# A two-layer transformer block on eight cores: feed-forward pieces and join of the last stage placed around single states, two projections placed in the first attention slots

## The diff under test

Of the first half's four projections the last two leave the beginning and go into half slots 0 and 1, with their copies, and use PSUM banks 6 and 7 in place of 0 to 3; the first mixing (`mixed0`) goes to half slot 1 and the hidden product of the first feed-forward with its followers two half slots later. In the last stage `b_y`, `b_zy` and `b_w` are cut in halves with one state between each, the four groups of `b_ffn_out` go behind the join, most of them into the state loop of half 1, and the residual add, the clamps, the query path, the spreads and the order of the closing reads are moved with them. In half 0 the spread of the join is ScalarE's whole; in half 1 it stays shared.

```diff
@@ -432,11 +432,21 @@
             return 4 + h if s else 6
-        QUAD = {"k0": 1, "relu0": 2, "er0": 3, "turn1": 5, "turned1": 6, "v2_0": 9, "fo0": 9, "eg1": 10, "values1": 7,
+        QUAD = {"k0": 3, "relu0": 4, "er0": 5, "mixed0": 1, "turn1": 5, "turned1": 6, "v2_0": 9, "fo0": 9, "eg1": 10, "values1": 7,
                 "values1b": 14, "mixed1": 13, "sign": 14, "alpha": 14, "G1": 13, "ramp": 16, "k1": 19, "relu1": 20, "er1": 21,
                 "v2_1": 22, "fo1": 23}
         PROJECT_AT = (25, 27, 29, 31)
+
+        FIRST_PROJECT_AT = (0, 1)
+
+
+        def first_projection(half, pair):
+            return half == 0 and pair >= 2
+
+
+        def projection_bank(half, pair):
+            return 6 if half or first_projection(half, pair) else 2 * (pair % 2)
         BINARISED_AT = (33, 35)
...
@@ -830,7 +840,7 @@
             def place_q(half, pair):
                 nth = half * PAIRS + pair
                 tiles = slice(half * 4, half * 4 + 4)
-                at = (2 * (nth % 2) if half == 0 else 6)
+                at = projection_bank(half, pair)
                 act.wait_ge(S("q_projected"), nth + 1)
                 act.activation(Qp[:, tiles, pair, :], bank(at).rearrange("p (t n) -> p t n", t=4), ACT.Copy, scale=SCALE).then_inc(S("q_placed"), 1)
...
@@ -974,12 +984,12 @@
                     cp(s, Yc[:, half, :].rearrange("p g j -> p (g j)"), bank(x)[:, 0:256], f"Y{c}_ready", f"Y{c}_done")
-            def l_spread(halves):
+            def b_spread(s, halves, blocks=range(NB)):
                 for x in halves:
                     c = "ab"[x]
                     half = slice(x * GH // 2, (x + 1) * GH // 2)
-                    act.wait_ge(S(f"Z{c}_ready"), count(f"Z{c}_ready", 1))
-                    for q in range(2, NB):
+                    act.wait_ge(S(f"Z{c}_ready"), count(f"Z{c}_ready", s))
+                    for q in blocks:
                         r = slice(q * SUB, (q + 1) * SUB)
                         ins = act.activation(Tx[r, half, q * SUB:(q + 1) * SUB], Zc[r, 1, half, :], ACT.Copy)
                     ins.then_inc(S(f"Tx{c}_spread"), 1)
...
@@ -1069,51 +1079,53 @@
                 f_logs(1)
                 f_gam(1)
                 f_keys(1, (1,))
+                b_spread(0, (0,))
                 b_first(1, 1)
+                b_spread(0, (1,))
                 f_sigmoids(1, 6, 3)
                 f_decay(1, 1)
                 b_maps(0)
                 l_values()
                 f_hidden(1, range(FT))
-                act.preload_act_table_set(EXP_LN_TABLE)
-                f_sigmoids(1, 9, 3)
                 b_inverse(1)
                 b_join(1, (0,))
+                act.preload_act_table_set(EXP_LN_TABLE)
+                b_join(1, (1,))
+                f_sigmoids(1, 9, 3)
+                b_spread(1, (0,), range(2, NB))
+                b_spread(1, (1,), range(2, NB))
                 l_squares(0)
-                b_join(1, (1,))
                 l_query_logs()
-                l_spread((0,))
                 f_keys(1, (0,))
-                l_spread((1,))
                 spread(1, Px[:, :, :], Pc_of(1), "Px_ready", "Pc_ready")
                 b_maps(1)
+                l_out_gates()
                 b_values_out(1)
                 b_mo(1)
-                l_out_gates()
                 act.wait_ge(S("Ax_lower_ready"), count("Ax_lower_ready", 1))
                 b_read_squares(0)
                 b_read(0)
                 b_read_squares(1)
+                b_read(1)
                 b_turned(0)
-                b_read(1)
                 b_turned(1)
             place_q(0, 0)
             place_q(0, 1)
-            act.wait_ge(S("halo_zero"), 1)
+            act.wait_ge(S("zeroed"), 3)
             turned_x(0)
             even_values(0)
             turned_w3()
             even_values(1)
-            place_q(0, 2)
-            place_q(0, 3)
             for step in range(3):
                 sigmoid_step(eg[:, 0, :], 0, step)
             def extras(k):
                 quad_slot(k)
+                if k in FIRST_PROJECT_AT:
+                    place_q(0, 2 + FIRST_PROJECT_AT.index(k))
                 if k in PROJECT_AT:
                     place_q(1, PROJECT_AT.index(k))
                 if k in BINARISED_AT:
...
@@ -1210,6 +1222,8 @@
             def hidden(i):
                 pe.wait_ge(S("xrk_ready"), i + 1)
                 pe.wait_ge(S("w3T_ready"), 1)
+                pe.wait_ge(S("q_placed"), PAIRS)
+                pe.wait_ge(S("k_placed"), PAIRS)
                 pe.wait_ge(S("V_even"), 2 * i + 2)
                 if i:
                     pe.wait_ge(S("R_ready"), 2)
...
@@ -1270,10 +1284,13 @@
             def project(half, pair):
                 nth = half * PAIRS + pair
-                at = 2 * (nth % 2) if half == 0 else 6
-                if half == 0 and pair >= 2:
-                    pe.wait_ge(S("q_placed"), nth - 1)
-                    pe.wait_ge(S("k_placed"), nth - 1)
+                at = projection_bank(half, pair)
+                if half == 0 and pair == 2:
+                    pe.wait_ge(S("V_even"), 2)
+                    pe.wait_ge(S("V_odd"), 2)
+                if half == 0 and pair == 3:
+                    pe.wait_ge(S("q_placed"), nth)
+                    pe.wait_ge(S("k_placed"), nth)
                 if half == 1:
                     if pair == 0:
                         pe.wait_ge(S("R_ready"), 3)
...
@@ -1423,12 +1440,12 @@
                     ins.then_inc(S(f"tok{i}_turned"), 1)
-            def b_ffn_out(s, g):
-                wait(1, "h3_ready")
-                for t in range(FT):
+            def b_ffn_out(s, g, those=range(FT)):
+                wait(1, "h3_ready", "Pc_ready")
+                for t in those:
                     ins = pe.matmul(bank(ffn_bank(s))[:, g * P:(g + 1) * P], hT[:, t, g * P:(g + 1) * P], w2T[:, t, :],
                                     start=(t == 0), stop=(t == FT - 1))
-                if g == CH - 1:
+                if g == CH - 1 and those[-1] == FT - 1:
                     ins.then_inc(S("ffn_out"), 1)
...
@@ -1451,7 +1468,7 @@
                 elif s == 0:
                     wait_small(s, "kT_ready", "tok2_copied")
                 elif x:
-                    wait_small(s, "qT_ready", "acc_ready")
+                    wait_small(s, "qT_ready", "h3_ready")
                     wait(0, f"St{CH * NB}_ready")
                 else:
                     wait_small(s, "kT_ready", "gam_ready", "ctl0_raw")
...
@@ -1497,14 +1514,16 @@
                         ins.then_inc(S(f"ZY{c}_done"), 1)
-            def b_w(s, p, halves=(0, 1)):
+            def b_w(s, p, halves=(0, 1), start=0, stop=GH // 2):
                 wait(s, "Rv_ready")
                 for x in halves:
                     c = "ab"[x]
-                    wait(s, f"Tx{c}_ready")
                     if s:
-                        wait(s, f"Tx{c}_spread")
-                    systems(x, Tx[:, :, :], Rv[:, p, :, :], x).then_inc(S(f"W{c}_done"), 1)
+                        wait(s, f"Tx{c}_ready")
+                    wait(s, f"Tx{c}_spread")
+                    ins = systems(x, Tx[:, :, :], Rv[:, p, :, :], x, start, stop)
+                    if stop == GH // 2:
+                        ins.then_inc(S(f"W{c}_done"), 1)
             def b_pw(s, these=range(GH)):
...
@@ -1553,7 +1572,7 @@
             def b_ms(s, g, blocks=range(NB)):
-                wait_small(s, "MoT_ready", "Ov_ready")
+                wait_small(s, "MoT_ready", "Ov_ready", "acc_ready")
                 last = g * NB + blocks[-1] if s else CH * NB
                 if last:
                     wait(s, f"St{last}_ready")
...
@@ -1627,57 +1646,68 @@
                 l_conv(2)
                 f_decay(1)
                 b_w(0, 0, (1,))
-                l_conv(0, (0, 1))
+                l_conv(0, (0,))
                 b_ab(0, 0)
-                l_conv(0, (2, 3))
+                l_conv(0, (1,))
                 f_tokens(1, (2,))
+                f_hidden(1, 0)
                 b_state(0, 0)
-                f_hidden(1, 0)
+                f_hidden(1, 1)
                 b_state(0, 1)
-                f_hidden(1, 1)
+                f_hidden(1, 2)
                 b_state(0, 2)
-                f_hidden(1, 2)
+                f_hidden(1, 3)
                 b_state(0, 3)
-                f_hidden(1, 3)
+                l_conv(0, (2,))
                 b_state(0, 4)
+                l_conv(0, (3,))
+                b_state(0, 5)
                 l_gates()
-                b_state(0, 5)
-                b_y(1, (0,))
+                b_y(1, (0,), 0, GH // 4)
                 b_state(0, 6)
-                b_y(1, (1,))
+                b_y(1, (0,), GH // 4, GH // 2)
                 b_state(0, 7)
-                b_ffn_out(1, 0)
+                b_y(1, (1,), 0, GH // 4)
                 b_state(0, 8)
-                b_ffn_out(1, 1)
+                b_y(1, (1,), GH // 4, GH // 2)
                 b_state(0, 9)
```

(146 more changed lines are left out.)

## What the kernel has to compute

```python
xn = layernorm(x)
x = x + attention(xn) + gated_ffn(xn)      # 8 heads of 64, causal softmax, output gates
xn = layernorm(x)
x = x + delta_rule(xn) + binary_ffn(xn)    # 4 heads of 32; 128 -> 512 -> 128, gelu, binarised weights

# attention
q, k, v = (einsum('bnd,hde->bhne', t, w) for w in (wq, wk, wv))
out = einsum('bhij,bhje->bhie', softmax(causal(q @ k^T * scale)), v) * gates

# delta_rule, token by token
state = a * (state - b * (state k) k^T) + b * v k^T
read  = rmsnorm(state q)
out   = sigmoid(ctrl) * (read @ W_out + b_out) * sigmoid(ramp_logit)

# binary_ffn
h = gelu(x @ binarise(w1)^T + b1); out = h @ binarise(w2)^T + b2
```

## Baseline

| what | value |
|---|---|
| median of the timed runs | 298.22 us |
| the profiled execution's own time | 296.95 us |
| span of the slowest core (core 4) | 295.2 us |
| spans of all cores | 290.1 to 295.2 us |
| TensorE matmul busy | 254.1 us (86%) |
| VectorE busy | 191.3 us (65%) |
| ScalarE busy | 142.1 us (48%) |
| chain that ended last, by engine | PE 61%, DVE 21%, ACT 11%, issue 5% |

### Profiler output for the unedited kernel

The page is one execution under the profiler, slowest core; times in us unless marked ns, Lnnn a source line. Parts: engine busy times, 40 slices in busy tenths (PEclk is TensorE's granted clock), DMA queues, the critical chain, the costliest instruction groups (busy, mean ns, idle before and its releaser), DMA issues.

```text
span 295.2 us, 6643 instructions; the slowest of 8 cores (290.1 to 295.2 us)
## 1 busy us (share of the span) xinstructions
PE 254.1 (86%) x2613; PEld 181.7 (62%) x2613; DVE 191.3 (65%) x460; ACT 142.1 (48%) x334; POOL 68.9 (23%) x83
## 2 busy tenths in 40 slices
PE   0798879989988899998999999989979997996854
PEld 0345546465644665675777767667867657986743
DVE  3675466955744575779775489987589862673354
ACT  2133634637534565577455555547722387135311
POOL 1120130001992000746121001180160007000060
PEclk9999999999999999999999999999997997999955
DMA  5836000000000000000000000000000000000001
GB/s 133 177 97 193 2 1 0 2 0 2 0 0 2 0 4 0 2 0 2 0 2 3 3 0 3 2 0 2 0 2 2 3 0 3 0 2 2 2 2 36
DMA packets 9694, 5.10 MB, mean 17 GB/s; under 512 B 5184, under 2 KB 9152, under 8 KB 9664
## 3 DMA queue, kind: packets, MB, share of 16 engines
q1 hardware_dynamic: 9664, 4.68, 6.2%
HBM read 4.42 MB, written 0.26 MB: 16 GB/s over the span
## 4 chain that ended last, share of the span: by engine, by line
PE 61%; DVE 21%; ACT 11%; issue 5%; DMA 1%; POOL 0%; DVEq 0%; ACTq 0%
PE ps_all L1736 9%; PE ps_all L1756 8%; PE ps_all L1473 7%; PE ps_all L1719 7%; PE ps_all L1287 6%; DVE nb L2387 3%; PE ps_all L1552 3%; ACT Pbuf L1138 3%; PE ps_all L1238 2%; ACT PT L1129 2%; DVE Tt L2292 2%; DVE PT L2268 2%; PE ps_all L1743 2%; PE ps_all L1787 2%; DVE terms L2289 1%
## 5 line engine op out<-in xcount | busy, mean ns | idle before, releaser
L2387 DVE TENSOR_REDUCE nb<-ps_all 128x1 f32<-128x128 f32 (+7 forms) x64 | 45.4, 752 | 21.7 <-PE ps_all L1743 21.5
L1756 PE MATMUL ps_all<-PT,V 128*64 128x128 f32 x576 | 38.5, 277 | 11.3 <-ACT PT L1129 11.0
L1138 ACT ACTIVATE Pbuf<-ps_all,nb 128x128 f32<-128x128 f32 (+7 forms) x64 | 46.9, 742 | 2.3 <-DVE nb L2387 2.3
L1129 ACT ACTIVATE PT<-ps_all 128x384 f32<-128x384 f32 (+3 forms) x48 | 21.9, 489 | 53.5 <-PE ps_all L1719 53.5
L1719 PE MATMUL ps_all<-ident,Pbuf 128*128 128x128 f32 x288 | 43.9, 279 | 1.7 <-ACT Pbuf L1138 1.2
L1756 PEld LDWEIGHTS ps_all<-PT,V 128*64 128x64 f32 x576 | 31.4, 136 | 18.4 <-issue 17.5
L2268 DVE COPY PT<-ps_all 128x384 f32<-128x384 f32 (+3 forms) x48 | 25.2, 553 | 25.2 <-PE ps_all L1719 25.0
L1736 PE MATMUL ps_all<-K,Qp 64*128 64x512 f32 (+3 forms) x192 | 39.7, 517 | 0.1
L1719 PEld LDWEIGHTS ps_all<-ident,Pbuf 128*128 128x128 f32 x288 | 31.2, 141 | 7.7 <-issue 4.5
L1736 PEld LDWEIGHTS ps_all<-K,Qp 64*128 64x128 f32 x192 | 15.9, 185 | 15.1 <-issue 13.8
L2215 DVE TENSOR_TENSOR St<-ps_all,Bc 128x32 f32<-128x32 f32 x31 | 5.9, 190 | 18.1 <-PE ps_all L1552 18.0
(11 more groups left out here) (276 smaller groups left out, 471.2 us busy)
## 6 DMA issues: line engine op xcount, KB each, us to landing
taps<-taps_dram SPq DMA_DIRECT2D x1, 768.0 KB, 5.4
X<-in_L_attn_tokens_dram SPq DMA_DIRECT2D x2, 256.0 KB, 4.2
hT<-in_L_ffn_w_dram SPq DMA_DIRECT2D x2, 256.0 KB, 4.7
Tt<-unit_dram SPq DMA_DIRECT2D x2, 256.0 KB, 7.5
wq_sb<-in_L_attn_wq_dram SPq DMA_DIRECT2D x1, 256.0 KB, 4.0
wk_sb<-in_L_attn_wk_dram SPq DMA_DIRECT2D x1, 256.0 KB, 5.2
kqT<-in_L_attn_wv_dram SPq DMA_DIRECT2D x1, 256.0 KB, 3.8
wo_sb<-in_L_attn_wo_dram SPq DMA_DIRECT2D x1, 256.0 KB, 5.5
```

Source lines behind the costliest of these rows:

```text
L1129: act.activation(turned_weights(p, 1)[:, first * P:last * P], turn_bank(part)[:, 0:(last - first) * P], ACT.Copy).then_inc(S("PTb_copied"), 1)
L1138: act.activation(weights_of(p, hh)[:, 0:W], heads_banks(p, hh)[:, 0:W], ACT.Exp, bias=nb[:, u:u + 1], accum_out=rs[:, u:u + 1]).then_inc(S ...
L1756: ins = pe.matmul(bank(5)[64 * hh:64 * hh + 64, pair * P:(pair + 1) * P], V[:, j, (2 * pair + hh) * E:(2 * pair + hh + 1) * E], turned_wei ...
L2387: v.tensor_reduce(nb[:, u:u + 1], heads_banks(p, hh)[:, 0:W], AX.X, ALU.max, negate=True).then_inc(S("max_ready"), 1)
```

## Forecast, written ahead of the run

TensorE's work was taken as the chain ahead of the first scores and from the last stage's join to the decay maps. Sum: 298.2 - 1.3 (front) - 4.0 (last stage) + 1.8 (loop) - 0.3 (clock) = 294.4 us, range 291 to 298.5.

## On the chip

The edit cost 1.2% of the run time.

The changed kernel took 299.94 us (median of 4 runs, 299.56 to 303.01) against 297.91 us for the kernel before in the same comparison. The ratio, which leaves out one run before of 320.95 us in which the chip was in a slower state, is 1.0117, with a 95% interval from 1.0071 to 1.0162: slower by about 1.2%, or 3.5 us, where 3.8 us less was forecast. The two medians by themselves lie only 2.0 us apart, so the loss is surer in its sign than in its size.

The account below looks back on a forecast made before the run.

Parts of the forecast that it names:

- the 1.3 us of the front: Front, slots 0 and 1: two projections fill TensorE waits and VectorE mixing leaves the way to the first maximum; 1.3 us saved.
- the 2.3 us up to the queries' transposes: Last stage: about 4.5 us leaves the join, but the query path becomes the limit, so only 2.3 us is saved.
- Behind the queries' transposes: Last stage: map products start about 1 us sooner; four fewer ahead of the first state save another 0.7 us.
- State loop: Last stage's loop: 1.2 us added for six feed-forward halves, 0.6 for the residual among the states and later reads.
- Clock: Near the end, granted clock 0.72: fuller TensorE work could hold it up, giving 0.3 us back.
- The way to the other side: Slower case: query path and state loop each cost 3 us more than counted, clock falls earlier; 300.5 us.

Follow-up runs that it names:

- the front part alone: The kernel before with only the two later first-half projections moved into half slots 0 and 1, with their followers: 300.0 us against 296.99 us, ratio 1.0111.
- the last stage's part: The kernel before with only the last stage's changes, the first four projections staying ahead of the slots: 298.69 us against 296.99 us, ratio 1.0068.

## Review

### Why the prediction was wrong

The forecast was 294.4 us, 3.8 less than before; the change measured 3.5 us more (299.94 us, ratio 1.0117 to the kernel before). The main cause of the loss is a reordering for which the forecast had no term, so that it stood at nothing: on TensorE, the convolution pieces and the feed-forward's hidden products changed places around the map products and the first six states of half 0. With that order alone put back, and all else of the change in place, the kernel took 297.0 us against 297.6 us before (ratio 0.998, 0.9945 to 1.0009). That takes away the loss, but the gain that was forecast does not come with it: for that, two terms failed as well, the 1.3 us of the front, which came out as a loss of 0.5 to 0.7 us, and the 2.3 us up to the queries' transposes, which came out as 0.9 us lost. The durations alone, on one core at full clock of each kernel and with the mean of the first maximum, add up to about 1.3 us more than before (4.9 us more behind the first maximum, which comes 3.6 us earlier). The rest of the loss is time at the low clock.

How it costs. Before, the hidden products came behind the states 0 to 3, one each. In the change the first hidden product stands ahead of the first state and all move up by one. The second then waits for ScalarE's copy of the tokens, and the third 0.73 us for ScalarE's first activations, which stand behind that copy and a table load of 1.28 us. The state adds come 1.39 and 2.00 us apart where it is 1.02 and 1.08 with the old order, and VectorE, which adds them between the last columns of the triangular solve, is late with them: from the first state add to the solve's last transpose it took 7.22 us with this order and 6.14 with the old one. From the last tile's scales to that transpose it was 44.57 us against 43.33 at full clock, so 1.2 us.

To this comes the clock. The granted clock has two levels in these rows, 1.00 and 0.50, that is 2.4 and 1.2 GHz, and windows show their mean. In the profiles of the four kernels that have this order, 11 of 32 cores took 8.8 to 10.4 us from the first state add to that transpose in place of 7.2; in the four that don't have it, none of 32 took over 6.8. In the loop of the last states, too, four of the changed kernel's cores took 14.3 us at the low clock, and with the old order put back all eight took 12.7 to 13.0. The changed kernel's slowest core was one of the eleven: TensorE idle for 1.32 us ahead of the first state and for 0.73 ahead of the third hidden product, then that product at 2.07 us in place of 1.1, a clock of 0.66 between 236 and 246 us, and 49.5 us for the way that takes 44.57. The waits alone don't decide it: the same kernel's core 2 had the same two and stayed at a clock of 1.00. What makes the difference between cores is open. The time is that of the slowest of eight cores, so one such core is enough. The kernel before has slow stretches too, but later, in the join, where five of its cores took 16.6 to 18.4 us to the queries' transposes in place of 15.1, and none of the changed kernel's over 16.1.

By the Trainium skill, page "TensorE: Matmul & The Clock Gate", section "What's actually happening", the throttled state is the default and activity is what releases it; the rows of this core agree, since the clock stood at 1.00 from 226 to 239 us, with TensorE busy 9.97 of the first 10 us, and was down at 0.50 from 239.5, behind the wait of 1.32 us and with the second one begun. Not every row fits it: with the front part alone the clock stayed at 0.50 for ten microseconds (246.5 to 256.5 us) in which TensorE was busy throughout. That the engine takes its matmuls in the order of the program is stated by the Trainium skill too, page "PSUM — Partial Sum Buffer", section "Engine vs sequencer instructions"; the rows agree: the add of the second state ended at 239.56 us, and the third state, which needed nothing more, still went behind the hidden product that began at 240.00.

Point by point:

- **Projections in slots 0 and 1, forecast to save 1.3 us by filling waits of 0.95 and 0.5 us: wrong.** The first maximum comes 3.6 us earlier in the mean of the cores, and the second tile's scales 4.3 us later after it. With this part alone the mean core reached those scales 0.5 us later than before. The 0.95 us brought nothing: the projection of 1.79 us is ahead of the first transpose in TensorE's order and outlasts the wait, its copies stand ahead of VectorE's own copy in the slot, and the hidden products that used to fill these slots went to later ones. Moving the second projection half a slot later changed the way by 0.1 us; a wait of 0.77 us for the first one's copy stayed.
- **Query path, forecast to limit the gain of the shorter join to 2.3 us: the mechanism was right, the size was wrong by 3.2.** The queries' transposes came 16.04 us behind the solve where they had come 15.13, so 0.9 us was lost (1.2 with the solve's own 0.3). The squares on ScalarE were put behind the spreads of both halves of the join, and VectorE's sums behind its second subtraction. With these two moved ahead they came at 14.72 us on all cores, and the kernel's ratio to the one before went from 1.0117 to 1.0066 (the intervals overlap). That is still only 0.4 us sooner than in the kernel before, so more than this path stood in the way of the 2.3.
- **Behind the queries' transposes, forecast at 1 and 0.7 us saved: held, and more.** At full clock the map products came 1.7 us sooner after them (4.70 us for 6.39), the first state 0.8 us sooner (4.75 for 5.51).
- **State loop, forecast at 1.8 us more with residual and reads: too small.** It grew by 2.2 us (12.77 for 10.62), and without the six half groups of feed-forward it took 11.2 to 11.5, so these cost 1.3 to 1.6 us where 1.2 was charged. But the last four steps of the 10.62 stood at a granted clock of 0.50 and took 0.91 to 0.97 us each in place of 0.69; an estimate without that is a growth of about 3.1 us. (By its own row of 0.97 us for a group the forecast's half group is 0.49 us, not 0.53; six of them less the 0.28 us idle in each step make the 1.2 charged.) On the slowest core it took 14.35, since its first two steps ran at the low clock.
- **Clock, forecast to give 0.3 us back through fuller work: right near the end, wrong as a whole.** Near the end it did hold up, 0.91 between 275 and 285 us on the slowest core where it was 0.72, and by those last four steps it gave back nearly 1 us there (an estimate). But ahead of that it fell where it hadn't before, and that cost the slowest core several times as much.
- **The way to the other side** that the prediction named, a longer query path, a crowded loop and an earlier fall of the clock with 300.5 us together, is close to what came about. Its query path did come 3.2 us later than counted and the clock fell earlier; the loop cost only 0.4 us more than counted at full clock and 1.5 on the slowest core, not 3, and it didn't name the order ahead of the first states. So that its sum lies near the measured time is in part luck.

The parts of the change don't add up by their ratios: alone, the front part took 1.0111 and the last stage's part 1.0068 of the kernel before, together 1.0117. Half a microsecond of the front's loss is in its own durations (the second tile's scales on the mean core). The rest is in stretches at the low clock elsewhere, and which core gets how many of them is not settled here.

### What to carry to other kernels

Work moved off a chain gains only up to the next thing that the consumer waits for: name that other path with its own durations in its new order on each engine, before any of the removed time is counted. Look at what stands between the links of a serial chain in each engine's order; a filler whose own input isn't ready delays the link behind it, whose input is. And where the time is that of the slowest core, an idle microsecond on TensorE may cost several more through the clock, as on one core here, so compare single cores mark by mark and read the granted clock of each stretch.

### What the runs showed of the hardware

- Leaving three of four feed-forward groups out of the state loop did not make the kernel faster: 301.55 us (1.0167 of the kernel before, 1.0135 to 1.0200) where it took 299.94 with them (1.0117, 1.0071 to 1.0162). The steps came at 0.69 us at full clock and at 1.28 us at a granted clock of 0.50. Four of eight cores had the low clock in the loop, three of them to its end, and took 15.1 to 16.5 us for it where the other four took 11.2 to 11.5.
- Cores that run the same program with nearly the same waits differ by 5.7 us in one execution (292.6 to 298.3 us). Between the changed kernel's cores 2 and 7 the marks put 4.9 us into the solve and 1.6 into the loop, both in stretches at the low clock, less 1.1 us of an earlier start.
- The same stretch of 10 us, TensorE busy throughout in both, had 81 matmuls in one kernel and 49 in another, at a granted clock of 0.87 and 0.53 (the slowest core of each). The busy share doesn't show it.
